# Row of maxima in two halves by head pair, and a new slot layout, in a fused attention and experts kernel

### What is the reference?

```python
# x: 4 images of 32 x 32 tokens, 384 channels; 12 heads of width 32
q, k, v = (heads(x @ W + b) for W, b in ((Wq, bq), (Wk, bk), (Wv, bv)))   # x normalised by channel
attn = jnp.einsum('bqd,bkd->bqk', q, k) / np.sqrt(32)
attn = attn + rel_bias_h[..., :, None] + rel_bias_w[..., None, :]          # q times relative tables
out = softmax(attn) @ v
x = x + out @ Wp + bp
# then layer norm, a shared SwiGLU expert and the best 2 of 3 routed ones, added to x
x = x + shared(t) + sum(weight_e * expert_e(t))
```

### What was edited?

The minimum, the transpose, the copy and the DMA are each made twice per unit, for tiles 0 to 7 (heads 0 and 1) and for tiles 8 to 15 (heads 2 and 3). The first half is transposed in slot 15, the second in slot 28. Slot 0 of a unit waits for the first transfer, slot 2 for the second. `nmT` becomes 8 partitions with a pair axis. Other items get new slots, some of them different in even and odd units.

```diff
 G_COLS = 2 * P + SIDE
 G_ROW = 2 * G_COLS
 
-BT_AT, DEN_AT = (-2, 0), 2
-MAX_AT = (0, 1, 1, 2, 3, 4, 5, 6, 7, 8, 9, 10, 11, 12, 13, 14, 15, 16, 17, 17, 18, 19, 20, 21, 22, 22, 23, 24, 24, 25, 26, 26)
+BT_AT, DEN_AT = (-4, -1), 2
+MAX_AT = (0, 1, 2, 2, 3, 4, 5, 6, 8, 8, 9, 10, 11, 12, 12, 14, 15, 15, 16, 16, 17, 19, 20, 21, 22, 22, 23, 23, 24, 25, 26, 26)
+NM_AT = (15, 28)
 RECS = 2
-Q_AT = 6
-G_AT = (11, 13)
-PROJ_AT = (18, 23, 27, 29)
-K_AT = (9, 16)
-V_AT, VT_AT = (17, 22), (19, 25)
-V_EARLY, VT_EARLY = (16, 21), (19, 23)
-X_AT, LN_AT = (1, 21), (11, 27)
-T_AT = (22, 24, 25, 26, 29, 31, 33, 39)
+REC_AT, EVAC_AT, HIGH_AT, LOW_AT = (4, 5), 7, 12, 11
+Q_AT = (6, 7)
+G_AT = ((9, 12), (11, 13))
+GIN_AT = (20, 22)
+PROJ_AT = ((19, 23, 26, 30), (18, 23, 27, 31))
+K_AT, KIN_AT = (8, 16), 21
+V_AT, VT_AT = (17, 23), (21, 26)
+V_EARLY, VT_EARLY = (17, 22), (19, 27)
...
+    for pair, n in enumerate((48, 71)):
+        put(("nmc", 0, pair), ve=z + n - 1)
+        put(("nm", 0, pair), pe=z + n)
+        put(("lo", "nm", 0, pair), ve=z + n)
+        put(("nmdma", 0, pair), sp=z + n + 0.5)
...
-            put(("nmc", w), ve=at + 27)
-            put(("nm", w), pe=at + 28)
-            put(("lo", "nm", w), ve=at + 28)
-            put(("nmdma", w), sp=at + 28)
+            for pair, n in enumerate(NM_AT):
+                put(("nmc", w, pair), ve=at + n - 1)
+                put(("nm", w, pair), pe=at + n)
+                put(("lo", "nm", w, pair), ve=at + n)
+                put(("nmdma", w, pair), sp=at + n + 0.5)
         if v < NU:
-            n = at + Q_AT
+            n = at + Q_AT[h]
             product(("q", v), n)
             put(("hi", "q", v), act=n + 1)
             put(("lo", "q", v), ve=n + 1)
             put(("qout", v), sp=n + 2)
             for t in range(QT):
-                n = at + G_AT[t // 2]
+                n = at + G_AT[h][t // 2]
                 put(("G", v, *divmod(t, 2)), pe=n)
                 put(("hi", "G", v, *divmod(t, 2)), act=n + 1)
             put(("gout", v), sp=n + 1)
-            put(("gin", v), sp=n + 6)
+            put(("gin", v), sp=at + GIN_AT[h])
         if u:
             put(("take", u - 1), act=at + 2)
             put(("den", u - 1), pe=at + DEN_AT)
             for i in range(RECS):
-                put(("rec", u - 1, i), ve=at + 4 + i)
-            put(("evac", u - 1), ve=at + 4 + RECS)
-            put(("onsplit", u - 1), act=at + 5 + RECS, gp=at + 11)
+                put(("rec", u - 1, i), ve=at + REC_AT[i])
+            put(("evac", u - 1), ve=at + EVAC_AT)
+            put(("onsplit", u - 1), act=at + HIGH_AT, gp=at + LOW_AT)
             for t in range(QT):
-                n = at + PROJ_AT[t]
+                n = at + PROJ_AT[h][t]
                 put(("proj", u - 1, t), pe=n)
                 put(("lo", "proj", u - 1, t), ve=n + 1)
...
-            k_at = K_AT
             for half in range(HALVES):
                 s = ("k", gi + 1, half)
-                n = at + k_at[half]
+                n = at + K_AT[half]
                 product(s, n)
                 put(("hi", *s), act=n + 1)
                 put(("lo", *s), ve=n + 1)
                 put(("kout", gi + 1, half), sp=n + (1.5 if half == 0 else 2))
-            put(("kin", gi + 1), sp=n + 4)
+            put(("kin", gi + 1), sp=at + KIN_AT)
...
-        nmT = sb("nmT", [TILES, P], F32R)
+        nmT = sb("nmT", [TILES // 2, 2, P], F32R)
...
+                    elif s[0] == "nmdma":
+                        u, pair = s[1:]
+                        sp.wait_ge(misc_free, freed(("nm", u, pair)))
+                        to = Q[MAX_ROW:MAX_ROW + 1, u % HALVES, B, 2 * pair:2 * pair + 2]
+                        sp.dma_start(to.rearrange("a j (t n) -> a (j t) n", n=P).bitcast(F32), nmT[:, pair, :].bitcast(F32)).then_inc(max_in[pair], 16)
...
                         elif item[0] == "nm":
-                            if item[1]:
-                                ve.wait_ge(max_in, item[1] * 16)
-                            nc.vector.tensor_copy(nmT[:, :], ps[0:TILES, 0:P]).then_inc(misc_free, 1)
+                            u, pair = item[1:]
+                            if u:
+                                ve.wait_ge(max_in[pair], u * 16)
+                            nc.vector.tensor_copy(nmT[:, pair, :], ps[0:TILES // 2, 0:P]).then_inc(misc_free, 1)
...
                     elif s[0] == "nmc":
-                        ve.wait_ge(mx_done, (s[1] + 1) * 2 * TILES)
-                        nc.vector.tensor_tensor(nm_min[:, :], nm[:, 0, :], nm[:, 1, :], ALU.min).then_inc(nm_done, 1)
+                        u, pair = s[1:]
+                        ve.wait_ge(mx_done, (2 * u + pair + 1) * TILES)
+                        of = slice(pair * TILES // 2, (pair + 1) * TILES // 2)
+                        nc.vector.tensor_tensor(nm_min[:, of], nm[:, 0, of], nm[:, 1, of], ALU.min).then_inc(nm_done, 1)
...
                 elif s[0] == "nm":
-                    pe.wait_ge(nm_done, s[1] + 1)
-                    nc.tensor.transpose(ps[0:TILES, 0:P], nm_min[:, :], ident[:, :]).then_inc(misc_full, 1)
+                    u, pair = s[1:]
+                    pe.wait_ge(nm_done, 2 * u + pair + 1)
+                    nc.tensor.transpose(ps[0:TILES // 2, 0:P], nm_min[:, pair * TILES // 2:(pair + 1) * TILES // 2],
+                                        ident[:, :]).then_inc(misc_full, 1)
                 elif s[0] == "slot":
                     n = s[1]
                     u, at = divmod(n, SLOTS)
                     gi, h = divmod(u, HALVES)
                     kt, j = divmod(at, HG)
+                    if at in (0, 2):
+                        pe.wait_ge(max_in[at // 2], (u + 1) * 16)
                     if at == 0:
-                        pe.wait_ge(max_in, (u + 1) * 16)
                         pe.wait_ge(qb_moved, (u + 1) * 16)
                         pe.wait_ge(misc_free, freed(("bt", u, 1)))
                     if n >= ST_BANKS:
```

More of the change, by code:

```diff
@@ L47 @@
 G_ROW = 2 * G_COLS
-BT_AT, DEN_AT = (-2, 0), 2
-MAX_AT = (0, 1, 1, 2, 3, 4, 5, 6, 7, 8, 9, 10, 11, 12, 13, 14, 15, 16, 17, 17, 18, 19, 20, 21, 22, 22, 23, 24, 24, 25, 26, 26)
+BT_AT, DEN_AT = (-4, -1), 2
+MAX_AT = (0, 1, 2, 2, 3, 4, 5, 6, 8, 8, 9, 10, 11, 12, 12, 14, 15, 15, 16, 16, 17, 19, 20, 21, 22, 22, 23, 23, 24, 25, 26, 26)
+NM_AT = (15, 28)
 RECS = 2
-Q_AT = 6
-G_AT = (11, 13)
-PROJ_AT = (18, 23, 27, 29)
-K_AT = (9, 16)
-V_AT, VT_AT = (17, 22), (19, 25)
-V_EARLY, VT_EARLY = (16, 21), (19, 23)
-X_AT, LN_AT = (1, 21), (11, 27)
-T_AT = (22, 24, 25, 26, 29, 31, 33, 39)
+REC_AT, EVAC_AT, HIGH_AT, LOW_AT = (4, 5), 7, 12, 11
[6 more added lines that the diff above has]
+V_EARLY, VT_EARLY = (17, 22), (19, 27)
+X_AT, LN_AT = (8, 20), (11, 25)
+T_AT = (23, 25, 25, 25, 27, 33, 34, 39)
 FIRST = -200
@@ L378, in attention @@
         nm_done = sem("nm_done")
-        max_in = sem("max_in")
+        max_in = [sem(f"max_in{pair}") for pair in range(2)]
         s_full = sem("s_full")
@@ L519, in run @@
                                 sp.dma_start(g_skewed[:, t, :, table], of.rearrange("p (j n) -> p j n", j=HG)[:, :, 0:SIDE]).then_inc(g_in, 16)
[L520 to L524, removed]
             sp.dma_start(xres[:, 0:4, :], tiles(x, 0, 4)).then_inc(x_in, 16)
```

### What does the profiler show before the change?

How to read it: one execution, slowest core, us unless ns; L and a number is a source line. 1 busy time by engine, 2 the same in 40 slices (tenths; PEclk the granted TensorE clock), 3 DMA queues, 4 the chain that set the end, 5 groups by cost and what they waited for, 6 DMA issues and landing times. The chain is left out here.

```text
span 2438.9 us, 31044 instructions
## 1 busy us (share of the span) xinstructions
PE 2226.3 (91%) x11152; PEld 1622.9 (67%) x11152; DVE 1271.0 (52%) x2215; ACT 1005.3 (41%) x1617; POOL 1542.3 (63%) x1115
## 2 busy tenths in 40 slices
PE   4799999999899998999984699999899999999997
PEld 3455555555555555555542588888788888888886
DVE  5556767667676676666661555453233332323332
ACT  2254554545545455455442322222333433334341
POOL 3177776777768777677776322123877777686762
PEclk8699999999999999999997799999999999999999
DMA  6444542545425454253401412122345444454532
GB/s 217 99 100 102 126 111 68 158 105 132 110 69 161 105 129 110 68 158 99 93 20 43 150 40 79 40 53 98 107 147 150 122 137 119 134 137 138 146 85 26
DMA packets 249608, 261.51 MB, mean 107 GB/s; under 512 B 120688, under 2 KB 212592, under 8 KB 242160
## 3 DMA queue, kind: packets, MB, share of 16 engines
q1 hardware_dynamic: 224080, 167.36, 26.3%
q0 software_dynamic: 25376, 92.17, 13.3%
HBM read 169.43 MB, written 89.84 MB: 106 GB/s over the span
## 5 line engine op out<-in xcount | busy, mean ns | idle before, releaser
L599 POOL TENSOR_TENSOR psum_acc<-psum_acc,PT 128x512 f32<-128x512 f32 x576 | 724.7, 1286 | 80.8 <-ACT PT L670 74.8
L670 ACT ACTIVATE PT<-bank 128x512 f32<-128x512 f32 x768 | 456.9, 598 | 566.1 <-PE bank L918 540.0
L780 DVE TENSOR_REDUCE nm<-bank 128x1 f32<-128x512 f32 x768 | 517.8, 685 | 268.3 <-PE bank L899 266.4
L1465 DVE TENSOR_TENSOR bank<-bank,gated 128x512 f32<-128x512 f32 x156 | 109.1, 699 | 562.9 <-PE bank L1498 562.7
L1498 PE MATMUL bank<-hT_hi,ws_hi 128*128 128x512 f32 x936 | 369.8, 395 | 21.2 <-POOL ws_lo L1154 16.6
L1154 POOL TENSOR_TENSOR ws_lo<-raw,ws_hi 128x2304 fp32r<-128x2304 f32 x57 | 303.9, 5343 | 122.0 <-ACT ws_hi L1249 121.7
L1498 PE MATMUL bank<-hT_lo,ws_hi 128*128 128x512 f32 x936 | 370.4, 396 | 0.0
L1498 PE MATMUL bank<-hT_hi,ws_lo 128*128 128x512 f32 x936 | 370.4, 396 | 0.0
L899 PE MATMUL bank<-K,Q 128*128 128x512 f32 x768 | 335.6, 454 | 25.5 <-issue 11.7
L917 PE MATMUL bank<-Q,K 128*128 128x512 f32 x768 | 325.8, 424 | 30.5 <-DMA Q<-nmT 28.7
L899 PEld LDWEIGHTS bank<-K,Q 128*128 128x128 f32 x768 | 145.8, 194 | 248.9 <-DVE nm L780 139.8
(11 more groups left out here) (182 smaller groups left out, 3065.5 us busy)
## 6 DMA issues: line engine op xcount, KB each, us to landing
g_rows<-g_flat SPq DMA_DIRECT2D x192, 128.0 KB, 2.6
Q<-q_rows SPq DMA_DIRECT2D x72, 256.0 KB, 4.2
K<-k_rows SPq DMA_DIRECT2D x36, 512.0 KB, 8.3
k_rows<-staging SPq DMA_DIRECT2D x24, 512.0 KB, 3.3
q_rows<-staging SPq DMA_DIRECT2D x24, 512.0 KB, 3.1
g_skewed<-g_rows SPq DMA_DIRECT2D x192, 64.0 KB, 2.6
out<-ring SPq DMA_DIRECT2D x9, 768.0 KB, 3.9
w_hi<-w_split SPq DMA_DIRECT2D x33, 192.0 KB, 3.6
```

Of the source, the lines that this page charges most:

```text
L599: nc.gpsimd.tensor_tensor(psum_acc[:, j, :], slot(s[1] - 1) if kt == 1 else psum_acc[:, j, :], slot(s[1]), ALU.add).then_inc(sum_done, 1)
L670: nc.scalar.activation(PT[:, n % PT_BUFS, :], st_ps[n % ST_BANKS][:, :], ACT.Exp).then_inc(exp_done, 1)
L780: nc.vector.tensor_reduce(nm[:, i % 2, i // 2:i // 2 + 1], mx_ps[i % 2][:, :], AX.X, ALU.max, negate=True).then_inc(mx_done, 1)
L1465: nc.vector.tensor_tensor(u_ps[K % 2][:, :], u_ps[K % 2][:, :], gated[:, K % 2, :], ALU.mult).then_inc(hid_done, 1)
```

### How long did it take before?

| | before |
|---|---|
| time, median of 3 runs (lowest to highest) | 2439.36 us (2437.79 to 2447.73) |
| the profiled execution: time, span | 2440.79 us, 2438.9 us |
| mean granted TensorE clock | 0.959 |
| TensorE matmuls busy | 2226.3 us (91%), 11152 instructions |
| VectorE busy | 1271.0 us (52%) |
| ScalarE busy | 1005.3 us (41%) |
| GpSimd busy | 1542.3 us (63%) |
| maxima reductions on VectorE (line 780) | 768, 517.8 us, 685 ns each |
| score matmuls A (line 917) | 768, from 102.6 to 1303.5 us |

### Faster or slower?

The edit saved 1.3% of the run time.

| | before | after |
|---|---|---|
| median (lowest to highest) | 2443.55 us (2437.79 to 2448.71, 4 runs) | 2409.51 us (2406.39 to 2410.13, 4 runs) |
| profiled execution: time, span | 2440.79 us, 2438.9 us | 2410.13 us, 2408.4 us |
| mean granted TensorE clock | 0.959 | 0.962 |
| first to last score matmul of attention | 1200.9 us | 1171.3 us |
| TensorE matmuls busy | 2226.3 us | 2208.2 us |

The ratio is 0.9874 with a 95% interval of 0.9849 to 0.9899: 1.3% faster. (The median of before here has one more run than the one at the top.) In the two traces attention, from its first to its last score matmul, is shorter by 29.6 us, and everything behind it took 1135.4 and 1135.3 us, so the difference lies in attention. The remaining 0.8 us between the spans lie ahead of the first score matmul.

The account below looks back on a forecast made before the run. TensorE was taken to carry attention. Savings of 16 us (early start), 7 (clock) and 2 (bias transposes), less 5 for added transposes, gave about 20 us: 2439 - 20 = 2419 us, range 2400 to 2440.

Parts of the forecast that it names:

- The early start of slots 0 and 1: At the change of unit, matmuls on the first half fill most of each 2.5 us stall: 16 us saved.
- The row's transfer is held up behind K rows and Q rows: At the change of unit, the small transfer queues behind K and Q rows; slot 0 started 1.78 us late.
- The added 24 transposes: In attention at slot 15, each added transpose perhaps waits 0.2 us: 5 us lost.
- Moving the bias transposes: To slots -4 and -1, spreading ScalarE's and VectorE's work at the change of unit: 2 us saved.
- The clock gives 7 us back: Behind the stalls at the change of unit, TensorE's granted clock recovers: 11 times about 0.6 us, 7 us saved.
- The wait for the minimum at slot 28: TensorE's wait for VectorE's minimum ahead of the transpose, 21.8 us in 13 places, stays.
- The strongest way to the other side: In attention VectorE gets about 0.75 us more per unit, doubled maxima at slots 15 and 16: 2452 us; slower chance 0.08.

### Why the prediction came true in the time and not in the reason

The forecast was 2419 us, faster by about 20 us. Measured were 2409.5 us, faster by 34 us by the medians and by 1.3% by the ratio, inside the range of 2400 to 2440. The main cause was not the one that the sum was built on: **the new slots of the other work carry the gain.** With the new layout and the row of maxima left whole the kernel took 2404.67 us (0.9859 of before, 0.9831 to 0.9887); with the split alone on the old layout it took 2464.32 us (1.0101, 1.0070 to 1.0132). The whole change is at 0.9874 (0.9849 to 0.9899).

- *The early start of slots 0 and 1 fills most of each stall at the change of unit and saves 16 us (27.3 less 11).* This is the step that failed. The forecast knew that the next wait, for the Q rows, stood right behind, but let only 1 us of each stall come back there. Nearly all of it came back: the wait for the row (27.3 us in 11 places) went to zero, and the wait of the maxima matmul for the Q rows rose from 2.3 to 30.7 us. The first maxima matmul started 3.83 us after the last score matmul before and 3.74 us after. Made to wait for both halves at slot 0, all else as in the changed kernel, it came at 3.67 us and the kernel took 2415.24 us (0.9903, 0.9872 to 0.9934). So the early start is worth 7 us by the ratios, which the intervals don't set apart from zero, and in the two traces attention took 1171.1 us without it and 1171.3 us with it.
- *The row's transfer is held up behind K rows and Q rows.* Right for the K rows, and it is the reason for the point above. Before, the row of 8 KB was issued behind K transfers of 3 times 512 KB and landed 0.30 us after the last of them, as a mean of 11 changes (2.84 and 2.54 us). The Q rows did not hold it: they were issued 0.7 us behind it and landed 0.93 us after it (3.77 us). All of them leave from the same queue of SyncE. The Trainium skill, "DMA: Bandwidth & Descriptors", section "Queues, rings and completion order", states that each DMA engine consumes the descriptors of its ring of that queue in ring order; the trace of the kernel before agrees, with the row 0.30 us behind the K transfers. Between whole transfers the order is not strict: in the changed kernel the second half of the row, issued behind the K transfers too, landed ahead of the last of them in 7 of 11 changes, by 0.24 us in the mean of all (2.24 and 2.48 us). But a smaller or earlier row leaves what holds the Q rows where it is. With the split on the old layout and the first half made in slot 20, not 15, a delay fell behind the issue of the K transfer; TensorE then waited 6.8 us for the Q rows and 11.0 us for the row, not 29.9 us for the Q rows, and the kernel took 2449.32 us (1.0033, 1.0020 to 1.0045).
- *The added 24 transposes cost 5 us.* Mis-sized. On the old layout each added transpose lengthened its slots by 1.2 to 1.4 us in both places tried: by 1.3 and 1.2 us in slots 14 and 15 (even and odd units), by 1.4 and 1.3 us in slots 19 to 21. Over 23 units that is about 29 and 32 us. TensorE has to wait for VectorE's minimum, whose input is the reduction just made, and in slot 15 a product has to wait for a PSUM bank of G too. In the new layout the added transpose costs 0.9 us in slot 15 of even and 0.8 us of plain odd units (2.4 against 1.6 us in both, with the split and without).
- *Moving the bias transposes gives 2 us.* The size was fair for that one item, which alone gave nothing (1.0004, 0.9989 to 1.0018), but it was the only part of the layout that the sum had. The maxima and bias transposes together gave 0.9916 (0.9888 to 0.9943), everything but the maxima 0.9875 (0.9851 to 0.9899), all of the layout 0.9859. No single wait of the size of the stall stood for that gain. With the layout alone the time of TensorE without a matmul, between the first and the last slot, fell from 86.5 to 69.2 us, although the stall for the row grew from 27.3 to 31.6 us; the other 20 us went out of its busy time, whose matmul ends are modelled.
- *The clock gives 7 us back.* By the clock records from 120 us to the last slot, TensorE spent 40.8 us at 1.2 GHz before and 23.8 us after. At half speed that is 8.5 us at most, so the size was fair, but the early start is not its source: with slot 0 waiting for both halves it was 23.8 us as well, and with the layout alone 30.6 us. The forecast had read 1.6 us behind one stall and took 0.6 for each of 11, without a reason.
- *The wait for the minimum at slot 28 stays.* It fell in the layout alone, from 21.8 to 12.0 us, and stood at 24.1 us in the changed kernel, where there are two of them per unit.
- *The strongest way to the other side: VectorE gets more work and frees the maxima banks later, 2452 us.* The split alone was slower, by 24.5 us, but not in this way: the weight loads of the maxima matmuls waited 125.9 us for VectorE's reductions before and 127.8 us with the split alone. What was added is the waits for the minimum (26.4 us, 21.8 before) and, ahead of the K products, for a bank of G (13.2 us, none before). In the changed kernel VectorE's busy time rose by 23.4 us, and it was faster all the same.

So the sum of 20 us held two errors of opposite sign: 16 us for the early start, where taking it away cost 7 by the ratios, with 5 us for added work that costs about 29 on the old layout, and on the other side over 30 us of layout left out. That the time fell inside the range was luck. Whether the split as it stands is worth its cost stays open: the changed kernel and the one with the layout alone differ by 0.15% in their ratios, and their intervals overlap. In the traces attention took 1171.3 us with the split and 1163.5 us without, but the spans are the same 2408.4 us: behind attention, where the two programs are the same, the one without took 6.6 us more, with 109.1 us at 1.2 GHz against 95.9. Also open is which of the single items (Q, G, K, V, the projections, the layer norm of the next image) gives how much; they were moved together.

### What carries over to other kernels?

Before a wait is priced as saved, look for the next wait in the same engine's list and for what releases it: if both are released by the same backlog in one queue, moving the first only renames it. A small extra item on an engine that runs in order costs the chain that it waits for (here 0.8 to 1.4 us for a transpose of 8 columns that takes 0.27 us), not its own length. In a timetable tuned to the slot, price the list of moved slots with as much care as the headline change; the difference of each slot's length between two traces shows where it went.

### What did the runs show of the hardware?

The minimum over 8 columns on VectorE, far less work than a reduction of 512 columns at 685 ns, shows a median of 611 ns in the changed kernel and 1012 ns in the one with the split alone, and a lowest of 166 ns in both. Tile nm_min of the changed kernel, ns as lowest/median/highest, then who waited:

```profile
L791 DVE TENSOR_TENSOR nm_min<-nm x48: 166/611/4196, 88.4 to 1233.0; 128x8 f32<-128x8 f32 x48
...
PE bank L911: 25.2, 36
```

The same tile with the split alone:

```profile
L790 DVE TENSOR_TENSOR nm_min<-nm x48: 166/1012/5555, 90.5 to 1286.6; 128x8 f32<-128x8 f32 x48
```

In one unit of that run it starts at 444.72 us, 0.04 us behind the recorded end of the reduction whose result it needs (443.99 us plus 0.69), and shows 1.05 us. So the recorded length is not the size of its work; what else it holds was not tested. The row of maxima landed 1.8 us after its issue at best; in its slowest case, issued behind K rows, it took 6.5 us before and 8.2 us with the new layout and an unsplit row.

Behind attention three of these kernels run the same program, and their traces grow longer with the time that TensorE spent at the lower clock: 1135.3 us with 95.9 us at 1.2 GHz in the changed kernel, 1138.5 us with 102.6 us where slot 0 waited for both halves, 1141.9 us with 109.1 us in the layout alone. Why that time differs is not shown.
